# Nine distances at once, carried as exact float32r pairs, in the deformable convolution of a fused conv block

**Profile.** The page is one execution under the profiler, slowest core; times in us unless marked ns, Lnnn a source line. Parts: engine busy times, 40 slices in busy tenths (PEclk is TensorE's granted clock), DMA queues, the critical chain, the costliest instruction groups (busy, mean ns, idle before and its releaser), DMA issues.

```text
span 574.1 us, 7803 instructions; the slowest of 8 cores (571.2 to 574.1 us)
## 1 busy us (share of the span) xinstructions
PE 486.4 (85%) x2454; PEld 305.6 (53%) x2454; DVE 363.2 (63%) x815; ACT 346.9 (60%) x805; POOL 190.4 (33%) x404
## 2 busy tenths in 40 slices
PE   0499949999925798789999897999999999999990
PEld 0343314555514244457777674554676767877760
DVE  3402475798989688876766985454666666667504
ACT  1255501524431014998898985775998899999733
POOL 1000003666645068543652543031122343321000
PEclk9999968999966899899999998999999999999996
DMA  8766610514000000000000000000000002000003
GB/s 193 196 143 155 153 26 1 132 43 114 27 5 0 4 8 10 7 2 2 0 1 1 2 1 3 1 14 2 10 1 0 2 2 112 2 1 1 1 0 116
DMA packets 10405, 21.44 MB, mean 37 GB/s; under 512 B 3189, under 2 KB 5257, under 8 KB 10232
## 3 DMA queue, kind: packets, MB, share of 16 engines
q1 hardware_dynamic: 10360, 20.89, 14.1%
HBM read 5.27 MB, written 3.21 MB: 15 GB/s over the span
## 4 chain that ended last, share of the span: by engine, by line
PE 57%; ACT 15%; DVE 14%; issue 8%; SPq 3%; DMA 2%; POOL 1%; ACTq 0%; POOLq 0%; DVEq 0%
PE pair L1591 10%; PE pair L1602 8%; PE pair L1522 6%; PE pair L1575 6%; PE pair L1630 6%; ACT pair L993 5%; PE pair L1558 5%; PE pair L1559 4%; ACT S L997 3%; ACT sampled L971 3%; PE pair L1613 3%; PE pair L1494 2%; DVE S L1340 2%; DVE S L1330 2%; DMA x<-in_x 2%
## 5 line engine op out<-in xcount | busy, mean ns | idle before, releaser
L993 ACT ACTIVATE pair<-pair 121x560 f32<-121x560 f32 (+1 forms) x180 | 124.0, 689 | 35.2 <-PE pair L1630 34.9
L1330 DVE SCALAR_TENSOR_TENSOR S<-pair,S 121x280 f32<-121x280 f32 (+1 forms) x180 | 86.7, 482 | 74.2 <-ACT S L997 73.0
L1591 PE MATMUL pair<-S,gT 121*128 121x225 f32 (+3 forms) x416 | 132.0, 401 | 0.8 <-DVE S L1340 0.5
L1602 PE MATMUL pair<-sampled,def_w 128*128 128x280 f32 (+2 forms) x378 | 123.5, 415 | 0.7 <-ACT sampled L971 0.7
L1221 DVE SCALAR_TENSOR_TENSOR xp<-pair,gw,vp 128x448 f32<-128x448 f32 x119 | 78.3, 679 | 23.6 <-PE pair L1559 22.7
L971 ACT ACTIVATE sampled<-pair 128x225 f32<-128x225 f32 (+2 forms) x208 | 83.8, 404 | 15.4 <-PE pair L1591 14.3
L997 ACT ACTIVATE S<-pair 121x280 f32<-121x280 f32 (+1 forms) x180 | 78.7, 437 | 0.1
L1602 PEld LDWEIGHTS pair<-sampled,def_w 128*128 128x128 f32 x378 | 69.6, 190 | 13.8 <-issue 1.5
L1591 PEld LDWEIGHTS pair<-S,gT 121*128 121x128 f32 x416 | 67.6, 191 | 13.4 <-ACT sampled L971 3.4
L827 POOL TENSOR_TENSOR y_im<-y_im,xp 128x448 f32<-128x448 f32 x42 | 44.9, 1069 | 52.0 <-DVE xp L1227 47.4
L827 POOL TENSOR_TENSOR xp<-xp 128x448 f32<-128x448 f32 x42 | 45.4, 1081 | 39.6 <-DVE xp L1227 35.6
(11 more groups left out here) (155 smaller groups left out, 659.9 us busy)
## 6 DMA issues: line engine op xcount, KB each, us to landing
stage<-xp SPq DMA_DIRECT2D x48, 130.2 KB, 2.4
stage<-xp SPq DMA_DIRECT2D x72, 72.2 KB, 2.1
x<-in_x SPq DMA_DIRECT2D x2, 896.0 KB, 7.5
out<-d_im SPq DMA_DIRECT2D x1, 1568.0 KB, 5.2
x<-in_x SPq DMA_DIRECT2D x2, 672.0 KB, 9.2
out<-vp SPq DMA_DIRECT2D x3, 448.0 KB, 3.6
def_w<-in_def_w SPq DMA_DIRECT2D x1, 576.0 KB
sel<-in_sel SPq DMA_DIRECT2D x1, 429.6 KB
```

Source lines behind the costliest of these rows:

```text
L993: nc.scalar.activation(both, both, ACT.Abs).then_inc(ax_ready.sem, 1)
L1330: nc.vector.scalar_tensor_tensor(to, bank[2 * (q % 2) + 1][0:SRC, 0:columns(q // TAPS)], -1.0, to, ALU.add, ALU.mult).then_inc(p_ready.sem, 1)
L1591: mm(bank[BANKS["sample", i, k][0][0]][:, 0:nt * SIZE[b] * SIZE[j]], gT[:, j, :], s_of(i)[:, t0:t0 + nt, :, START[j]:START[j] + SIZE[j]], ...
L1602: last = mm(bank[BANKS["conv", i, p][0][0]][:, 0:n], def_w[:, t, :], samples_of(i)[:, t, at:at + n], start=t == 0, stop=t == TAPS - 1)
```

**Starting point.**

| | before |
|---|---|
| time, median of 3 | 577.56 us (577.06 to 577.71) |
| profiled execution, its own time | 575.89 us |
| its span, slowest core | 574.1 us (cores 571.2 to 574.1) |
| granted clock of TensorE, mean | 0.95 |
| PE busy | 486.4 us, 85% |
| ACT busy | 346.9 us, 60% |
| DVE busy | 363.2 us, 63% |
| POOL busy | 190.4 us, 33% |

**Reference program.**

```python
x = x + first_conv_block(group_norm(x))      # grouped 3x3 conv, attention kernel, 9 weighted taps
x = x + deform_block(group_norm(x))          # the part of the change

# deform_block: offsets from a 3x3 conv, a (dy, dx) for each of 9 taps and each pixel
py = row - 1 + ky + off_y[k];  px = col - 1 + kx + off_x[k]
# bilinear: the sum over all source pixels (sy, sx)
sample[k] = sum( x[sy, sx] * relu(1 - |py - sy|) * relu(1 - |px - sx|) )
out = relu(group_norm( sum_k deform_w[:, :, k] @ sample[k] ))
```

**Change tried.** A distance no longer is made for each of 121 source pixels. Per band and axis two bf16 matmuls make the distances of all taps to the 11 source lines at once (5 taps x 11 lines and a row of ones, on rows 0 to 55, and a second copy on rows 64 to 119; the other four taps in the second bank). ScalarE takes the abs into float32r storage, and once more of the second copy in PSUM; VectorE subtracts, so that the rows from 64 hold what the first copy lost in rounding. This is done at steps 2 and 5 of the band before, one axis each, and takes one of the two PSUM pairs in turn with the hats. The hats of a tap then are two float32r matmuls that pick the lines and subtract 1 on the way. Abs per tap and cut go away; the product has its sign from a min with 0. Sampling writes back in place: three field buffers rotate instead of S and `sampled`, two inner tiles share one eviction (six samples in a band of 5 rows, at steps 0, 1, 3, 4, 6 and 7), and the convolution's output leaves in one copy. The order of the bands changes, so that a band of 8 rows always falls on the large buffer.

```diff
-ORDER = list(range(TILES - 2)) + [TILES - 1, TILES - 2]
+ORDERS = ([*range(TILES - 4), TILES - 1, *range(TILES - 4, TILES - 1)], [1, 2, 0, *range(3, TILES - 2), TILES - 1, TILES - 2])
+FIELDS = 3
 AXES = 2
 OFFCH = AXES * TAPS
 REP = 32
 CROWS = 5
 OFFK = 3 * REP + CROWS
+HAT_TAPS = 5
+HAT_GROUPS = -(-TAPS // HAT_TAPS)
+HAT_ONE = HAT_TAPS * WIN
+HAT_LOW = 64
+HAT_ROWS = HAT_LOW + HAT_ONE
...
 def pieces(size):
+    if size * 2 * TSTEP * TAPS <= 512:
+        inner = [range(j, j + 2) for j in range(1, TILES - 1, 2)]
+    else:
+        inner = [range(j, j + 1) for j in range(1, TILES - 1)]
     out = []
-    for j in range(TILES):
-        n = size * SIZE[j]
-        if n * TAPS <= 512:
-            out.append((j, 0, TAPS))
+    for tiles in [range(0, 1), *inner, range(TILES - 1, TILES)]:
+        if size * TAPS * sum(SIZE[j] for j in tiles) <= 512:
+            out.append((tiles, 0, TAPS))
         else:
-            out += [(j, 0, 5), (j, 5, TAPS - 5)]
+            out += [(tiles, 0, 5), (tiles, 5, TAPS - 5)]
     return out
 
...
+def pieces_at(band, t, last):
+    n = len(pieces(SIZE[band]))
+    if n > TAPS:
+        return [t] if t < TAPS else list(range(TAPS, n))
+    at = tuple(range(n)) if last else SAMPLES_AT
+    return [at.index(t)] if t in at else []
+
+SAMPLES_AT = (0, 1, 3, 4, 6, 7)
...
     q = g * TAPS + t
-    first = [q] if q % (TILES * TAPS) == 0 else []
-    return first + ([q + 1] if (q + 1) % (TILES * TAPS) else [])
+    first = [("dist", g, a) for a in range(AXES)] + [("hats", q)] if q % (TILES * TAPS) == 0 else []
+    ahead = [("hats", q + 1)] if (q + 1) % (TILES * TAPS) else []
+    if t in HATS_AT and (g + 1) % TILES:
+        ahead += [("dist", g + 1, HATS_AT.index(t))]
+    return first + ahead
...
+    beside_hats = [0]
...
             step, t = at
-            for q in hats_at(step, t):
-                take(("hats", q), 2 * (q % 2), 2 * (q % 2) + 1)
+            for use in hats_at(step, t):
+                take(use, 2 * (beside_hats[0] % 2), 2 * (beside_hats[0] % 2) + 1)
+                beside_hats[0] += 1
...
-        S = sb("S", [C, s_edge + s_mid])
-        sampled = sb("sampled", [C, s_edge + s_mid])
+        fields = sb("fields", [C, s_edge + (FIELDS - 1) * s_mid])
         R_0 = sb("R_0", [OFFK, PIX], BF16)
+        far_of = [sb(f"far_{i}", [HAT_ROWS, AXES, HAT_GROUPS, rows * HW], F32R) for i, rows in enumerate((EDGE, TSTEP))]
...
+        def field_of(g):
+            slot, size = g % FIELDS, SIZE[band_of(g)]
+            assert size == TSTEP or slot == 0
+            at = s_edge + (slot - 1) * s_mid if slot else 0
+            return fields[:, at:at + TAPS * size * HW].rearrange("p (t r w) -> p t r w", t=TAPS, w=HW)
...
             def read_sample(i, k):
                 b = band_of(i)
-                j, t0, nt = pieces(SIZE[b])[k]
-                n = SIZE[b] * SIZE[j]
+                tiles, t0, nt = pieces(SIZE[b])[k]
+                n = SIZE[b] * sum(SIZE[j] for j in tiles)
                 act.wait_ge(slot_mm.sem, SLOT["sample", i, k] + 1)
-                src = bank[BANKS["sample", i, k][0][0]][:, 0:nt * n].rearrange("p (t q) -> p t q", t=nt)
-                at = SIZE[b] * START[j]
-                nc.scalar.activation(samples_of(i)[:, t0:t0 + nt, at:at + n], src, ACT.Copy,
-                                     scale=1.0 if i < ACT_CUTS else -1.0).then_inc(slot_read.sem, 1)
+                src = bank[BANKS["sample", i, k][0][0]][:, 0:nt * n]
+                to = field_of(i)[:, t0:t0 + nt, :, across(tiles)]
+                if len(tiles) == 1:
+                    to = to.rearrange("p t r w -> p (t r) w")
+                    src = src.rearrange("p (q w) -> p q w", w=SIZE[tiles[0]])
+                else:
+                    to = to.rearrange("p t r (j w) -> p j (t r) w", j=len(tiles))
+                    src = src.rearrange("p (j q w) -> p j q w", j=len(tiles), w=SIZE[tiles[0]])
+                nc.scalar.activation(to, src, ACT.Copy, scale=-1.0).then_inc(slot_read.sem, 1)
...
-            def distances(q):
+                nc.scalar.activation(rows3(d_of[i // TILES])[:, START[b]:START[b] + SIZE[b], cols],
+                                     bank[BANKS["conv", i, p][0][0]][:, 0:n].rearrange("p (r w) -> p r w", r=SIZE[b]),
+                                     ACT.Copy).then_inc(slot_read.sem, 1)
+            def distances(g, a):
+                act.wait_ge(far_mm.sem, g * AXES + a + 1)
+                both = pair[BANKS["dist", g, a][0][0] // 2][0:HAT_ROWS, :, 0:columns(g)]
+                nc.scalar.activation(far_hats(g)[:, a], both, ACT.Abs).then_inc(far_hi.sem, 1)
+                act.wait_ge(far_hi.sem, g * AXES + a + 1)
+                nc.scalar.activation(both[HAT_LOW:HAT_ROWS], both[HAT_LOW:HAT_ROWS], ACT.Abs).then_inc(far_first.sem, 1)
+            def hat_x(q):
                 act.wait_ge(bc_mm.sem, q + 1)
-                both = pair[q % 2][0:SRC, :, 0:columns(q // TAPS)]
-                nc.scalar.activation(both, both, ACT.Abs).then_inc(ax_ready.sem, 1)
-            def hat_x(q):
-                act.wait_ge(ax_ready.sem, q + 1)
-                nc.scalar.activation(s_tap(q), bank[2 * (q % 2)][0:SRC, 0:columns(q // TAPS)], ACT.Relu, scale=-1.0, bias=1.0
+                nc.scalar.activation(s_tap(q), bank[BANKS["hats", q][0][0]][0:SRC, 0:columns(q // TAPS)], ACT.Relu, scale=-1.0
                                      ).then_inc(hx_ready.sem, 1)
-            def cut(q):
-                act.wait_ge(p_ready.sem, q + 1)
-                nc.scalar.activation(s_tap(q), s_tap(q), ACT.Relu, scale=-1.0).then_inc(s_ready.sem, 1)
             def step(g, t):
-                q = g * TAPS + t
-                made = hats_at(g, t)
-                if made and made[0] == q:
-                    distances(made.pop(0))
+                far = [use[1:] for use in hats_at(g, t) if use[0] == "dist"]
+                if g < BANDS and t < TAPS and (g * TAPS + t) % (TILES * TAPS) == 0:
+                    for use in far:
+                        distances(*use)
+                    far = []
                 if g < BANDS and t < TAPS:
-                    hat_x(q)
-                for ahead in made:
-                    distances(ahead)
-                if g < ACT_CUTS and t:
-                    cut(q - 1)
+                    hat_x(g * TAPS + t)
+                for use in far:
...
+            def distances_low(g, a):
+                dve.wait_ge(far_first.sem, g * AXES + a + 1)
+                first = BANKS["dist", g, a][0][0]
+                low = far_hats(g)[HAT_LOW:HAT_ROWS, a]
+                nc.vector.tensor_tensor(low, pair[first // 2][HAT_LOW:HAT_ROWS, :, 0:columns(g)], low, ALU.subtract
+                                        ).then_inc(far_low.sem, 1)
             def product(q):
                 to = s_tap(q)
                 dve.wait_ge(hx_ready.sem, q + 1)
-                nc.vector.scalar_tensor_tensor(to, bank[2 * (q % 2) + 1][0:SRC, 0:columns(q // TAPS)], -1.0, to,
-                                               ALU.add, ALU.mult).then_inc(p_ready.sem, 1)
-            def cut(q):
-                to = s_tap(q)
-                if q == ACT_CUTS * TAPS:
-                    dve.wait_ge(s_ready.sem, q)
-                dve.wait_ge(p_ready.sem, q + 1)
-                nc.vector.tensor_scalar(to, to, 0.0, None, ALU.min).then_inc(s_ready.sem, 1)
+                nc.vector.scalar_tensor_tensor(to, bank[BANKS["hats", q][0][1]][0:SRC, 0:columns(q // TAPS)], 0.0, to,
+                                               ALU.min, ALU.mult).then_inc(p_ready.sem, 1)
...
             def samples(i, k):
                 b = band_of(i)
-                j, t0, nt = pieces(SIZE[b])[k]
+                tiles, t0, nt = pieces(SIZE[b])[k]
                 bank_free("sample", i, k)
-                pe.wait_ge(win_read.sem, WIN_GROUPS * i + j // WIN_TILES + 1)
-                mm(bank[BANKS["sample", i, k][0][0]][:, 0:nt * SIZE[b] * SIZE[j]], gT[:, j, :],
-                   s_of(i)[:, t0:t0 + nt, :, START[j]:START[j] + SIZE[j]], start=True, stop=True).then_inc(slot_mm.sem, 1)
+                pe.wait_ge(win_read.sem, WIN_GROUPS * i + tiles[-1] // WIN_TILES + 1)
+                n = nt * SIZE[b] * SIZE[tiles[0]]
+                for u, j in enumerate(tiles):
+                    last = mm(bank[BANKS["sample", i, k][0][0]][:, u * n:(u + 1) * n], gT[:, j, :],
+                              s_of(i)[:, t0:t0 + nt, :, across((j,))], start=True, stop=True)
+                last.then_inc(slot_mm.sem, 1)
...
+            def distances(g, a):
+                d, s = divmod(g, TILES)
+                at, n = START[band_of(g)] * HW, columns(g)
+                bank_free("dist", g, a)
+                if g == 0 and a == 0:
+                    pe.wait_ge(hat_w_set.sem, 1)
+                if s == 0:
+                    pe.wait_ge(coords_in.sem, 16 * (d + 1))
+                for c in NEW_CHUNKS[d][s]:
+                    pe.wait_ge(off_moved[c].sem, off_moved[c].value(d + 1, 0))
```

(148 more changed lines are left out.)

9 lines of the change are left out of this document (4 added, 5 removed).

**Predicted.** The prediction took TensorE's own work as the floor, ScalarE almost as full, with TensorE idling at the distances: 577.6 us, less 16 of relief, plus 108 of waits and 6 for first bands, gives 675 us, range 625 to 710.

**Outcome.** The edit cost 37.4% of the run time.

The changed kernel takes 794.11 us (median of 792.72, 792.53, 795.5 and 818.32) against 577.51 us: a ratio of 1.3743, 95% interval 1.3706 to 1.378, 216.6 us more. One of its runs, 818.32 us, had a lower clock on one die; it counts in the median and not in the ratio. The profiled execution took 792.72 us, its slowest core 790.9 us.

What follows compares the result with a forecast made beforehand.

Steps and rivals of the forecast that it cites:

- the wait and its chain: Hats of tap q+2 wait behind product, distance matmuls, both abs, subtraction and next product: about 4.1 us, hats to hats.
- three idle microseconds a distance: TensorE's idle time at each of 36 distances beside the bands, about 4.1 us against 1.0 us of work: 108 us.
- the sum: The forecast time: 577.6 us before, less 16 for relief, plus 108 for waits and 6 for first bands: 675 us.
- 16 us of relief: Gain from less ScalarE and VectorE work, some 0.1 us a step over 180 steps: at most 15 to 20 us.
- the distances' own matmuls: Two distance matmuls per distance on TensorE: 0.4 us in the chain, 0.25 in the 1.0 us of TensorE work.
- the start: Each image's first band has both distances ahead of its first hats: about 3 us more, 6 us in all.

**Why the prediction had the direction and the wait right, and left out the clock.**

**The main cause.** The changed kernel is 216.6 us slower mainly because of the 36 distances beside the bands: with them left out it took 599.3 us, 194.8 us less. Most of that is not their work but where they stand. For each tap TensorE writes the hats into one of two PSUM pairs, ScalarE takes one hat from it, VectorE multiplies it with the other, and only this product frees the pair. With ScalarE and VectorE taking the same distances one step later, behind the hat and the product that free the pair for the next hats, the kernel took 675.7 us, 118.4 us less; with TensorE's part moved too, 663.6 us. In the best order tried, the distances still cost 64.3 us. The 194.8 us fit what the traces show between the changed kernel and the one without them: TensorE's waits for product and subtraction were 131.8 us against 16.1, 116 more, and over the whole program it was busy 574.7 us against 496.5, 78 more. That is 194 us. Of the 78 us the distance matmuls were busy 17 us, part of it while other matmuls ran; the other 61 us or more are the same matmuls, taking longer at a lower clock.

**Right: the wait and its chain.** The prediction said that the hats of tap q+2 go back into the pair of q+1, whose product stands behind both abs and the subtraction, about 4.1 us from hats to hats, 36 times 3.0 us idle, 108 us. The changed kernel's waits for the product are 36 ahead of hats and 29 ahead of distances, 124.3 us in all, and 116 us more than without the distances. The chain was right, its length too short: hats to hats took 5.2 us on average. In a case with a short chain the distance matmuls to the next hats were 3.08 us (649.44 to 652.52), about as summed, and the rest lay ahead of them, where ScalarE had a finishing pass of the first image, 0.74 us, in its queue. But on average this part took 4.0 us; a copy of transposed tiles by VectorE ahead of the product (0.69 us at 661.83) is one thing that the sum had not in it. The Trainium skill (TensorE: Matmul & The Clock Gate, section "Architectural detail: the array is 16× 32×32, not 1× 128×128") says that ScalarE and VectorE take their instructions strictly first in, first out; the trace agrees: hats issued at 647.41 were taken at 651.23, right behind the second abs, though ScalarE had stood idle for 1.02 us before the first.

**Wrong, the step that failed: a wait was priced as idle time alone.** The prediction had three idle microseconds a distance and matmuls at the old rate around them. But the granted clock fell from 0.99 before to 0.85 over the deformable stretch, between the levels of 2.4 and 1.2 GHz: 30% of 547 us at the lower one. After a wait, a step of hats, samples and convolution took 2.65 us, at a clock of 0.50, instead of 1.53. The same matmuls were busy at least 61 us longer, and the sum had no such term. The clock is a cost of its own, beside the waits: with matmuls whose results nobody reads put into 28 of the waits, which did not bring the hats closer together (over all waits they lay some ten microseconds further apart), the kernel took 759.8 us, 34.3 us less, at a clock of 0.93. With only ScalarE's and VectorE's distances one step later, both costs fell at once: the clock was 0.94, TensorE's idle time 69 us and its busy time 48 us less.

The Trainium skill (the same page, section "HAM oscillation — how this bites in real kernels") describes a kernel whose recurring waits throttle TensorE every round, so that each next tile starts cold, and prices it as throttled time x (1 - 1.2/2.4). This trace agrees in kind (a clock of 0.50 behind a wait, 0.85 over the stretch). By that section it would be 0.30 x 547 x 0.5, about 82 us, an estimate that also counts throttled time in which TensorE idled; the busy times give between 61 us and the whole 78.

**Wrong: 16 us of relief.** The prediction expected 15 to 20 us from a freer ScalarE and VectorE. With the distances left out, ScalarE's busy time is down from 346.9 to 234.9 us, and yet the time from the first to the last hats is 323.5 us, 4.0 of it the distances of the second image's first band, against 315.8. TensorE was busy 311 of 329 us there before, so at most 18 us were to be had. Of these 12.1 were waits for the product; without the distances they still were 8.6. That the float32r hats cost TensorE no more was assumed; where it runs freely it holds, as convolution and hats take 0.73 us against 0.72.

**Mis-sized: the distances' own matmuls and the start.** The idle time was reckoned against a TensorE load that already held the 0.25 us of distance matmuls, and that load was never added: 36 x 0.25 = 9 us. For the first band of each image 6 us were put down; the two take 5.8 us (234.06 to 239.82) and 4.0 us (417.26 to 421.21, in the kernel without the later distances), 9.8 in all. And GpSimd's cast of the hat weights was in the diff and not in the sum: it waited for its transfer until 23.48 us, and the root of the first image, at 14.80 us before, came at 24.71. Moved behind the roots, it gave about 5 us back.

**The sum mended.** 675, + 78 for the longer busy TensorE (the clock and the distance matmuls), + 16 for relief that isn't there, + 8 for waits of 116 instead of 108, + 4 and + 5 for the first bands and the cast: 786 us, against 794.1 measured. Some 4 of the 8 us left lie between the first and the last hats, where the kernel without the distances is slower than the one before; why is not shown.

The last 64 us of the distances, in the best order tried, split into 36 us of waits (52.4 us against the 16.1 that the kernel without them has) and 27 us of longer busy TensorE (523.4 against 496.5 us), 17 of it at most the distance matmuls. What stays open is whether a PSUM pair of their own would remove the waits. All eight banks are in use, and it wasn't tried.

**What to carry to other kernels.**

Rare work that borrows a buffer from a rotation of two turns the other buffer into a rotation of one: its whole chain then belongs behind, not ahead of, the consumer that frees the next buffer, on every in-order queue that it touches; here that order alone was worth 118 of 217 us. Where such a wait recurs, price it twice, once as idle time (here 116 us) and once as slower matmuls after it (here 61 us or more). And relief on an engine counts only if the stretch waits for it: before, TensorE was busy 311 of 329 us.

**What was not expected of the hardware.**

- The clock fell at the end of two waits of only 1.40 and 2.16 us, with some 0.9 us of matmuls between them: from 648 to 652 us it was 0.99, from 652 to 656 us 0.50, and over 652 to 660 us, in which TensorE was busy 7.48 of 8 us, 0.58.
- Useless matmuls in a wait made the kernel faster, 794.1 to 759.8 us.
- The second abs, of 55 partitions, took 0.61 us, that of 119 partitions 0.64 us, both over 560 columns: leaving partitions out saved next to nothing.
- A start 9.6 us earlier in GpSimd's queue (root at 15.10 and not 24.71 us) came out as about 5 us at the end; the first convolution then ran at the lower clock, 3.90 us against 2.46 for 24 matmuls.
